# A ViT tower on one core: the attention's output product from float32 operands, an earlier start of expert 1's scores, and another cut of the expert loop

## The chip, the core and the metric

The kernel is one program on one core of a Trainium2 chip. The core has TensorE (PE) for matrix products, VectorE (DVE), ScalarE (ACT) and GpSimd (POOL) for elementwise work, SyncE (SP) as the issuer of most transfers, and 16 DMA engines. The engines run their own instruction streams and wait for each other on semaphores. PE writes to PSUM, eight banks of 2 KB for each of 128 partitions. The metric is the device time of one execution in microseconds (us), the median of several runs. The operands are float32 in memory.

## What is computed

Cut from the reference; `B` is 32 images, 36 patches each, 2 special tokens, width 256, 8 heads of 64, 8 experts with hidden width 512.

```python
h = tok_layernorm(concat(cls, patchify(x) @ W + b) + pos) * gamma + beta   # 32 x 37 x 256
h = concat(cls_tok, h)                                                     # 32 x 38 x 256
# attention, on layernorm(h): a decaying scan over the tokens
q, k, v = x @ Wq + bq, x @ Wk + bk, x @ Wv + bv
decay = sigmoid(alpha)
attn = softmax_over_heads(sum_d(q * k) / 8)
state = decay * state + (1 - decay) * attn * v          # over the tokens
out = (q * states + sigmoid(q * aug_param)) @ Wo + bo
h = h + layernorm(out) * ln_scale + ln_bias
# experts, on layernorm(h), flattened to xt
scores = softmax(xt @ wg)
top_scores, sel = top_k(scores.T, 1024)                 # each expert takes its 1024 best of 1216 tokens
routed = xt[sel] * top_scores
routed_out = (silu(routed @ w1) * (routed @ w3)) @ w2   # per expert
h = h + scatter_add(routed_out)
```

## The kernel before

**Tiles.** The 1152 patch tokens are nine slots of 128, and the special tokens are slot 0, with two columns. They are worked on in three chunks c = 0, 1, 2 of three slots (chunk 0 with the special slot as well, four slots). The inner width of 512 is four channel blocks m = 0 to 3.

**Precision.** Most products are done with every operand cut into a float16 high half and a float16 low half (what is left over). A product is then three float16 matmuls (`cut_products`, L1252 to L1260: high x high, high x low, low x high). ACT makes high halves, DVE low halves. Expert 0's chunks 0 and 1 are called lean: there both operands are taken in float32, and the program has one matmul for each product (L1352, L1417).

**The front** is written as four lists of stages, one for each engine (`PE_ORDER`, `ACT_ORDER`, `DVE_ORDER`, `POOL_ORDER`, L357 to L370), and each engine works its list off in order. The last digits of a name are the chunk and, where there is one, the channel block. F is a piece of the patch embedding (F210 is chunk 2, piece 1, slot 0 of the chunk: nine matmuls of 256 columns and one that adds the position), T the transposes to channels by tokens, q, k, v the projections, Q on DVE the product q x k, S the heads' logits, L their softmax, A the transpose of the attention weights, V their spread over the channels. R on DVE (L1180 to L1192) is the scan for one channel block: U, the scan, the product with q, and the addition of the tanh that ACT made (L790), which gives the gated states `qk` in float32. P is the cut of the gated states: ACT L806 makes `oTh`, DVE L1196 makes `oTl`. U3 is the same for Wo (ACT L749, DVE L849). O on PE is the product with Wo (L1554): for each slot of the chunk three float16 matmuls with 256 columns, on top of bo (L1549); forty such slot-products over all chunks and channel blocks. On DVE O takes the statistics, N and Z apply the second layer norm and the residual; POOL makes the reciprocal roots, and adds ln_bias to H (POOL's T, L623). G transposes the normed tokens to `y2T`, M is the router's product, K and G (on ACT, DVE) its softmax, which gives the scores SC. X scales the tokens by expert 0's scores and transposes them. H and D are expert 0's hidden products and down products by tile; the last part of down for chunk 0 is the special tokens' (L1371, sixteen products of two columns). I and J cut expert 0's and 1's weights (ACT L828, DVE L849).

**After the front** comes the search for each expert's 1024th score: ten rounds, one beside each hidden block n from n = 8 on (n counts blocks: expert x 12 + chunk x 4 + m). A round is seven small operations on DVE (L1018 to L1038) and ten matmuls on PE (L1275).

**Expert 1's tokens** are scaled by raw scores: PE transposes SC (L1598), ACT copies it to `rows` (L831), SP writes it to DRAM and reads it back broadcast over the partitions (L532 to L537), POOL multiplies (six operations, L632), ACT and DVE cut the result (L692 and L849) beside the blocks that `token_pieces` names. From expert 2 on the scores carry the selection, and all experts from 2 on are summed in PSUM without a break. Experts 0 and 1 (`RAW` = 2) are summed one at a time; DVE adds each tile to `OUT`, weighted by whether the expert keeps the token (L950, L953). Before expert 2's first sums five zero products of 512 columns (`zero_sums`, L1321) open the banks, and PE waits until DVE has read all sums of expert 1 (L1617).

**Experts** run chunk by chunk: four hidden blocks, then the down product of the chunk before. A block is two groups of six float16 matmuls (gate, up), ACT's silu (L700), DVE's product (L1047), ACT's high half (L710) and DVE's low half (L1055). Experts 2 to 5 run in a hardware loop, the others as straight code (`units`).

**Buffers.** Wo is staged in `wst`, in the half where expert 1's weights go later (L517 with par 1); `sB`, where the broadcast scores land, overlays `q0`, the even chunks' q and gated states.

## Time and profile before

| | us |
|---|---|
| median of 3 runs | 450.16 (448.73 to 456.99) |
| the profiled execution | 450.18 |
| its span in the trace | 448.4 |
| PE busy | 412.4 |
| DVE busy | 308.7 |
| ACT busy | 189.1 |
| POOL busy | 98.5 |

The span is the stretch in which the engines work. Busy is the time in which at least one instruction of the engine runs; a matmul's record covers its way through the array, and the next can start before it ends. A product from float32 operands is one matmul in the program and stands in the trace as two records. In the rows below, what stands in square brackets is the idle time of the engine before the instruction and what ended it.

### The profile page before, as it was taken

The page shows a single profiled execution, that of the slowest core. Times are in us where ns is not written, and L with a number is a line of the kernel's source. Part 1 is how long each engine was busy: PE and PEld are TensorE (multiplying, and loading weights), DVE is VectorE, ACT ScalarE, POOL GpSimd, SP SyncE. Part 2 cuts the span into 40 slices and gives each one's busy share as a digit, 9 for nine tenths or more (in the row PEclk, how much of TensorE's full clock was granted, in tenths as well). Part 3 has the DMA queues.
Part 4 walks back from the last instruction along what each step waited for, and adds up shares of the span by engine and source line. Part 5 has one row for each costly group of instructions (what it writes and reads, how often), then busy time and mean ns, then how long its engine had stood idle before and what let it go on. Part 6 is the DMA issues. An engine that isn't in the chain of part 4 may idle for free.

```text
span 448.4 us, 8051 instructions
## 1 busy us (share of the span) xinstructions
PE 412.4 (92%) x2972; PEld 286.0 (64%) x2972; DVE 308.7 (69%) x656; ACT 189.1 (42%) x368; POOL 98.5 (22%) x100
## 2 busy tenths in 40 slices
PE   6869998998878997899889999999999999999995
PEld 5747666575466663556556666767767776776664
DVE  4997799976966679976986665664674583663363
ACT  5457664664355644332424334333433433443321
POOL 1253210300202005040661232152062060100000
PEclk9989999979989997999999999999999999999999
DMA  8900060000000023003450050040032000000002
GB/s 274 407 15 1 20 263 1 1 1 0 0 1 1 1 72 127 1 1 83 169 193 1 2 194 1 1 189 6 0 113 80 0 0 0 1 0 2 0 37 77
DMA packets 7742, 26.24 MB, mean 59 GB/s; under 512 B 2030, under 2 KB 2510, under 8 KB 6558
## 3 DMA queue, kind: packets, MB, share of 16 engines
q1 hardware_dynamic: 7678, 25.82, 15.6%
q8 instruction: 20, 0.33, 0.3%
q14 instruction: 12, 0.10, 0.1%
q0 software_dynamic: 32, 0.00, 0.0%
HBM read 24.50 MB, written 1.32 MB: 58 GB/s over the span
## 4 chain that ended last, share of the span: by engine, by line
PE 67%; DVE 22%; issue 4%; ACT 4%; DMA 1%; SPq 1%; POOL 0%; DVEq 0%; ACTq 0%
PE bank L1257 19%; PE bank L1258 19%; PE bank L1259 19%; PE bank L1417 3%; PE bank L1352 2%; DVE front_weights L1055 2%; DVE front L1047 2%; DVE front L849 2%; DVE front L1185 2%; DVE front L1187 1%; DMA front<-xT 1%; DVE stats L857 1%; PE bank L1508 1%; DVE front L1192 1%; DVE front L1196 1%
## 5 line engine op out<-in xcount | busy, mean ns | idle before, releaser
L1047 DVE SCALAR_TENSOR_TENSOR front<-bank,front 128x384 f32<-128x384 f32 (+1 forms) x88 | 48.7, 554 | 75.9 <-PE bank L1259 74.0
L710 ACT ACTIVATE front_weights<-front 128x384 f16<-128x384 f32 (+1 forms) x88 | 46.1, 523 | 98.4 <-DVE front L1047 98.4
L1257 PE MATMUL bank<-front,wh 128*128 128x384 f16 (+1 forms) x240 | 79.1, 330 | 4.9 <-issue 2.0
L700 ACT ACTIVATE front<-bank 128x384 f32<-128x384 f32 (+1 forms) x96 | 46.1, 480 | 82.5 <-PE bank L1259 71.3
L1258 PE MATMUL bank<-front,wh 128*128 128x384 f16 (+1 forms) x240 | 79.2, 330 | 0.0
L1259 PE MATMUL bank<-front,wl 128*128 128x384 f16 (+1 forms) x240 | 78.9, 329 | 0.0
L632 POOL TENSOR_TENSOR odd_chunk<-y2T,front 128x384 f32<-128x384 f32 (+1 forms) x42 | 50.7, 1238 | 106.0 <-DMA front<-raw_rows_sp 38.5
L1257 PE MATMUL bank<-wh,front_weights 128*128 128x256 f16 x264 | 72.0, 273 | 1.8 <-DVE front L950 1.2
L1055 DVE TENSOR_TENSOR front_weights<-front,front_weights 128x384 f16<-128x384 f32 (+1 forms) x88 | 60.5, 687 | 18.8 <-ACT front_weights L710 18.1
L1259 PE MATMUL bank<-wh,front_weights 128*128 128x256 f16 x264 | 72.0, 273 | 0.0
L1258 PE MATMUL bank<-wl,front_weights 128*128 128x256 f16 x264 | 72.0, 273 | 0.0
L1257 PEld LDWEIGHTS bank<-front,wh 128*128 128x128 f16 x240 | 23.3, 97 | 21.8 <-issue 4.8
L1257 PE MATMUL bank<-odd_chunk,wh 128*128 128x384 f16 x112 | 36.5, 326 | 0.0
L1259 PE MATMUL bank<-odd_chunk,wl 128*128 128x384 f16 x112 | 36.5, 326 | 0.0
L1258 PE MATMUL bank<-odd_chunk,wh 128*128 128x384 f16 x112 | 36.5, 326 | 0.0
L849 DVE SCALAR_TENSOR_TENSOR wl<-wst,wh 128x512 f16<-128x512 f32 x48 | 35.4, 744 | 0.0
L1259 PEld LDWEIGHTS bank<-front,wl 128*128 128x128 f16 x240 | 23.6, 98 | 16.4 <-issue 0.9
L1257 PE MATMUL bank<-front_weights,front 128*128 128x256 f16 x94 | 27.4, 292 | 6.9 <-DVE front L1196 3.8
L1258 PEld LDWEIGHTS bank<-front,wh 128*128 128x128 f16 x240 | 23.5, 98 | 14.6 <-issue 0.5
L612 POOL TENSOR_SCALAR wh<-wst 128x3072 f16<-128x3072 f32 x6 | 16.5, 2753 | 61.3 <-PE bank L1259 61.3
L1257 PEld LDWEIGHTS bank<-wh,front_weights 128*128 128x128 f16 x264 | 25.8, 98 | 6.2 <-issue 1.4
L1258 PEld LDWEIGHTS bank<-wl,front_weights 128*128 128x128 f16 x264 | 25.8, 98 | 4.0
(217 smaller groups left out, 722.3 us busy)
## 6 DMA issues: line engine op xcount, KB each, us to landing
wst<-w SPq DMA_DIRECT2D x8, 1024.0 KB, 5.2
wst<-w SPq DMA_DIRECT2D x8, 512.0 KB, 6.4
front<-score_rows SPq DMA_DIRECT2D x6, 576.0 KB, 6.3
front<-xT SPq DMA_DIRECT2D x4, 576.0 KB, 8.3
wst<-wqkv SPq DMA_DIRECT2D x1, 1536.0 KB, 13.8
front<-xT SPq DMA_DIRECT2D x3, 384.0 KB, 4.9
out_patch<-front SPq DMA_DIRECT2D x3, 384.0 KB, 2.4
wst<-tok_w SPq DMA_DIRECT2D x3, 256.0 KB, 3.8
```

Of the source, the lines that this page charges most:

```text
L612: G.tensor_scalar(wh[:, par], wst[:, par], SW, 0.0, ALU.mult, ALU.add).then_inc(ew_hi, 1)
L632: ins = G.tensor_tensor(X32[:, k, a:a + w], y2T[:, k, a:a + w], sB[:, par, a:a + w], ALU.mult)
L700: A.activation(sg[:, m % 2, 0:w], hidden_bank(static, e, i, 0)[:, 0:w], ACT.Silu, scale=1.0 if is_lean(e, c) else 1.0 / (SXS * SW)).then_i ...
L710: A.activation(Hh[:, (par + c) % 2, m, 0:w], Tt[:, m % 2, 0:w], ACT.Copy).then_inc(h_hi, 1)
L849: return V.scalar_tensor_tensor(out=out, in0=src, scalar=scale, in1=hi, op0=ALU.mult, op1=ALU.subtract)
L1047: V.scalar_tensor_tensor(out=Tf[:, c, m, 0:w] if is_lean(e, c) else Tt[:, m % 2, 0:w], in0=hidden_bank(static, e, i, 1)[:, 0:w], scalar=ST ...
L1055: V.tensor_tensor(Hl[:, (par + c) % 2, m, 0:w], Tt[:, m % 2, 0:w], Hh[:, (par + c) % 2, m, 0:w], ALU.subtract).then_inc(h_lo, 1)
L1185: steps.then(V.tensor_tensor_scan(STt[:, a:a + B * SEG], DEC[:, a:a + B * SEG], U[:, a:a + B * SEG], 0.0, ALU.mult, ALU.add))
L1257: mm(out, ah, bh, start=start and i == 0, stop=False, skip_group_check=free)
L1258: mm(out, ah, bl, start=False, stop=False, skip_group_check=free)
L1259: ins = mm(out, al, bh, start=False, stop=stop and i == len(pairs) - 1, skip_group_check=free)
L1417: ins = mm(hidden_bank(static, e, i, which)[:, 0:w], w13_of(wst, par, which, k, m), lean[c][:, k, 0:w], start=k == 0, stop=k == EK - 1)
```

## The change

- The gated states and Wo go to the product in float32 (new L1576). Stages P and U3 are gone from ACT and DVE, with their buffers. The scale `SO` becomes 1/128, so that 2 x the output comes out, and the norm's epsilon follows it.
- `PE_ORDER`: F210 and F211 come earlier. O10 stands between the first two slots of the router's product M0 (now m0) and the rest. A2 stands before O11. The third down tile D02 stands before O23. The special tokens' part of down is a stage D03 behind X21. X20 and X21 stand before D10 to D12. X11 has a bank of its own.
- On ACT the tanh of v23 is a stage w23 of its own behind X01. On POOL the third bias addition T2 stands behind O1.
- **Early scores**: a stage Y1 transposes the scores of slots 0 to 6 before H10. SP writes and reads them back on their own, and POOL scales chunks 0 and 1 of expert 1 (X0, X1) before the last chunk's scores are there. ACT and DVE cut them beside blocks 8 and 9 instead of 10 and 11, chunk 2 beside block 14 instead of 12.
- SP loads expert 1's weights only when the last Wo product has read Wo.
- **Expert 2** is straight code, the loop runs over experts 3 to 6. Its first sums open their banks by themselves, each when DVE has read expert 1's sum there. The zero products are gone. DVE's sums of expert 1 move from blocks 22, 23, 24 and 28 to blocks 25 to 33; four low halves of expert 2's weights move from blocks 18 to 21 to later ones.
- At n = 19 ACT copies the score rows before it makes the block's high half.
- The last chunk's sums wait for single tiles, and the output leaves in pieces of 3, 2, 2 and 2 tiles with the special tokens' output behind the first.

```diff
-SX, SW, SY, SO, SXS, ST_ = 64.0, 256.0, 256.0, 64.0, 1024.0, 16.0
+SX, SW, SY, SO, SXS, ST_ = 64.0, 256.0, 256.0, 1.0 / 128.0, 1024.0, 16.0
...
-                   H01 H02 V22 H03 O20 D00 V23 D01 G10 O21 G11 O22 M1 O23 D02 X10 X11 H10 H11 H12 G20 H13 G21 M2 D10 D11
...
-        POOL_ORDER = "A0 C0 A1 T0 C1 A2 T1 C2 T2 O0 Z0 O1 Z1 O2 Z2".split()
...
+                   H01 H02 V22 H03 O20 D00 V23 D01 G10 O21 G11 O22 M1 D02 O23 X10 X11 Y1 H10 H11 G20 H12 G21 M2 H13
...
+        POOL_ORDER = "A0 C0 A1 T0 C1 A2 T1 C2 O0 Z0 O1 T2 Z1 O2 Z2 X0 X1".split()
...
+                    e, par = pair * 2 + (RAW + 1 + i), (RAW + 1 + i) % 2
                     unit(e, par, 1)
...
             if static and e < RAW:
-                pieces = {10: [(1, 0), (1, 1)], 11: [(1, 2), (1, 3)]}.get(i, [])
-                return [(0, 4), (0, 5)] if (e, i) == (1, 0) else pieces
+                first = {8: [(1, 0), (1, 1)], 9: [(1, 2), (1, 3)]}
+                second = {2: [(0, 4), (0, 5)], 10: [(1, 0), (1, 1)], 11: [(1, 2), (1, 3)]}
+                return (second if e else first).get(i, [])
...
-            return bank[4 if (c, k) == (NCH - 1, 1) else 7]
+            return bank[{(1, 1): 6, (2, 1): 4}.get((c, k), 7)]
...
+            sp.wait_ge(wo_mm, SLOTS)
             load_expert(1, 1)
...
-            sp.wait_ge(raw_ready, 2)
-            sp.dma_start(raw_rows.rearrange("e (s n) -> s e n", n=P), rows[0:TILES * NEXP, 0, :]
-                         ).then_inc(rows_out, 16)
+            raw_tiles = raw_rows.rearrange("e (s n) -> s e n", n=P)
+            sp.wait_ge(early_ready, 2)
+            sp.dma_start(raw_tiles[0:EARLY], rows[0:EARLY * NEXP, 0, :]).then_inc(rows_out, 16)
             sp.dma_start(raw_rows_sp, rows_sp[:]).then_inc(rows_out, 16)
             sp.wait_ge(rows_out, 32)
-            sp.dma_start(sB[:, 1, NSP:], raw_rows[1:2, :].to_broadcast([P, T])).then_inc(sB_in[1], 16)
-            sp.dma_start(sB[:, 1, 0:NSP], raw_rows_sp[1:2, :].to_broadcast([P, NSP])).then_inc(sB_in[1], 16)
+            sp.wait_ge(o_ready, MK * NCH)
+            sp.dma_start(sB[:, 1, NSP:NSP + EARLY * P], raw_rows[1:2, 0:EARLY * P].to_broadcast([P, EARLY * P])
+                         ).then_inc(early_in, 16)
+            sp.dma_start(sB[:, 1, 0:NSP], raw_rows_sp[1:2, :].to_broadcast([P, NSP])).then_inc(early_in, 16)
+            sp.wait_ge(raw_ready, 1)
...
-                sp.dma_start(out_patch[:, 3 * i:3 * i + 3], OUT[:, 3 * i:3 * i + 3]).then_inc(out_done, 16)
+            sp.wait_ge(out_ready, OUT_PIECES[0][1])
+            sp.dma_start(out_patch[:, 0:OUT_PIECES[0][1]], OUT[:, 0:OUT_PIECES[0][1]]).then_inc(out_done, 16)
             sp.wait_ge(osp_ready, 1)
             sp.dma_start(out_spec, osp).then_inc(out_done, 16)
-            sp.wait_ge(out_done, 16 * (1 + TILES // 3))
+            for a, b in OUT_PIECES[1:]:
+                sp.wait_ge(out_ready, b)
+                sp.dma_start(out_patch[:, a:b], OUT[:, a:b]).then_inc(out_done, 16)
...
                                     lnb.unsqueeze(1).to_broadcast([P, ns, E]), ALU.add).then_inc(bias_in, 1)
+                elif stage[0] == "X":
+                    pool.wait_ge(y2T_ready, EK * (c + 1))
+                    pool.wait_ge(wo_mm, SLOTS)
+                    pool.wait_ge(early_in, 32)
+                    scaled_chunk(1, c)
...
-                hidden_hi(e, par, c, m)
                 if static and n == 19:
...
                                  ACT.Copy).then_inc(asp_ready, 1)
+                hidden_hi(e, par, c, m)
...
+                elif stage == "Y1":
+                    act.wait_ge(early_mm, 1)
+                    A.activation(rows[0:EARLY * NEXP, 0, :], bank[7][0:EARLY * NEXP, 0:P], ACT.Copy
+                                 ).then_inc(early_ready, 1)
+                    A.activation(rows_sp[:], bank[7][0:NEXP, P:P + NSP], ACT.Copy).then_inc(early_ready, 1)
...
-                if i in (0, 3, 5):
+                if e is None and i in (5, 7):
+                    dve.wait_ge(last_mm, {5: 1, 7: TPC}[i])
+                    steps.wait()
+                elif i in (0, 3, 5):
...
-                               (1, {22: (0, 2), 23: (2, 3), 24: (3, 5), 28: (5, 9)})):
+                               (1, {25: (0, 2), 26: (2, 3), 29: (3, 4), 30: (4, 5), 31: (5, 6), 32: (6, 7), 33: (7, 9)})):
...
-                    if 6 <= i:
-                        if i == 6:
-                            dve.wait_ge(ew_hi, e + 4)
-                            if static and e == 1:
-                                dve.wait_ge(ew_lo, 12)
-                        weights_lo(1 - par, i - 6)
+                    first = static and e == 1
+                    if i == (8 if first else 6):
+                        dve.wait_ge(ew_hi, e + 4)
+                        if first:
+                            dve.wait_ge(ew_lo, 12)
+                    for piece in ({8: (0,), 9: (1,), 10: (2, 3), 11: (4, 5)}.get(i, ()) if first else
+                                  (i - 6,) if 6 <= i else ()):
+                        weights_lo(1 - par, piece)
...
-                    V.scalar_tensor_tensor(out=qk[:, m, 0:w], in0=th[:, m, 0:w], scalar=SO / 2, in1=qk[:, m, 0:w],
-                                           op0=ALU.mult, op1=ALU.add).then_inc(o_ready, 1)
-                elif stage[0] == "P":
-                    dve.wait_ge(o_hi, n + 1)
-                    V.scalar_tensor_tensor(out=oTl[:, m, 0:w], in0=qk[:, m, 0:w], scalar=SO / 2, in1=oTh[:, m, 0:w],
-                                           op0=ALU.add, op1=ALU.subtract).then_inc(o_lo, 1)
+                    V.scalar_tensor_tensor(out=qk[:, m, 0:w], in0=th[:, m, 0:w], scalar=1.0, in1=qk[:, m, 0:w],
+                                           op0=ALU.add, op1=ALU.add).then_inc(o_ready, 1)
...
-                if static and e < RAW:
+                if static and e <= RAW:
...
-                    pe.wait_ge(o_lo, n + 1)
+                    pe.wait_ge(o_ready, n + 1)
                     for i, s in enumerate(sl):
                         a, _ = slot_cols(s, c)
-                        ins = cut_products(wo_out(i), [((oTh[:, m, a:a + P], oTl[:, m, a:a + P]),
-                                                        (owh[:, m * E:(m + 1) * E], owl[:, m * E:(m + 1) * E]))],
-                                           start=False, stop=m == MK - 1, free=True)
+                        ins = mm(wo_out(i), qk_[par][:, m, a:a + P], ow[:, m * E:(m + 1) * E], start=False,
+                                 stop=m == MK - 1, skip_group_check=True)
                         if m == MK - 1:
                             ins.then_inc(wo_mm, 1)
...
+                    elif c == 1:
+                        pe.wait_ge(t_ready, HK)
...
-                        pe.wait_ge(y2T_ready, EK * NCH)
+                        pe.wait_ge(y2T_ready, EK * (c + 1))
...
-                if isinstance(e, int) and (e, c) == (RAW, 0):
-                    pe.wait_ge(sums_read, RAW * (TILES + 1))
-                    zero_sums(range(5))
```

**Where the order changes on PE, before the first hidden product of chunk 1.** Before, from the middle of O23 (its last four matmuls) to the specials of down; `front_weights` holds the float16 Wo and the hidden values, `front` the cut gated states:

```order
L1259 MATMUL bank<-front_weights,front 128x256
L1257 MATMUL bank<-front_weights,front 128x256
L1258 MATMUL bank<-front_weights,front 128x256
L1259 MATMUL bank<-front_weights,front 128x256
L1352 MATMUL bank<-wst,front_weights 128x256 [waits qk_ready,q_read,t_ready]
L1352 MATMUL bank<-wst,front_weights 128x256 x3
L1369 MATMUL bank<-zero 128x2
L1371 MATMUL bank<-front_weights,wst 128x2 x4
L1369 MATMUL bank<-zero 128x2
L1371 MATMUL bank<-front_weights,wst 128x2 x4
```

After, from D02 to Y1; L1361 is the down product, L1576 the product with Wo, L1629 are X10 and X11, L1611 and L1613 are Y1:

```order
L1361 MATMUL bank<-wst,front_weights 128x256 [waits qk_ready,q_read,t_ready]
L1361 MATMUL bank<-wst,front_weights 128x256 x3
L1576 MATMUL bank<-wst,front 128x256 [waits o_ready]
L1576 MATMUL bank<-wst,front 128x256 x2
L1629 MATMUL bank<-k,Y 128x128 [waits xs_hi,gate_sub,x0_scaled,y2T_ready,yT_lo]
L1629 MATMUL bank<-k,Y 128x128 [waits x0_scaled] x2
L1629 MATMUL bank<-k,Y 128x128 [waits x0_scaled,y2T_ready]
L1629 MATMUL bank<-k,Y 128x128 [waits x0_scaled] x2
L1611 MATMUL bank<-k,SC 48x128 [waits xs_hi,gate_sub,sc_ready,y2T_ready,yT_lo]
L1613 MATMUL bank<-k,SC 8x2
L1437 MATMUL bank<-odd_chunk,wst 128x384 [waits silu_ready,xs_hi,ew_in0]
```

The down tile has moved ahead of the last product with Wo, the specials (L1369, L1371) are no longer here, and the product waits for `o_ready`, the gated states themselves.

**On DVE, the last two scans of chunk 2.** Before; L1180, L1185, L1187, L1192 are one scan, L1196 the low half of the gated states:

```order
L1192 SCALAR_TENSOR_TENSOR front<-front 128x384 [waits act_step,th_ready,dve_step]
L1196 SCALAR_TENSOR_TENSOR front<-front 128x384 [waits o_hi] x2
L1180 TENSOR_TENSOR front<-bank,front 128x32x12 [waits aB_mm]
L1185 SCALAR_TENSOR_TENSOR front<-front 128x416 [waits u_ready,dve_step]
L1187 SCALAR_TENSOR_TENSOR front<-front 128x32x12 [waits dve_step]
L1192 SCALAR_TENSOR_TENSOR front<-front 128x384 [waits act_step,th_ready,dve_step]
L1196 SCALAR_TENSOR_TENSOR front<-front 128x384 [waits o_hi]
```

After, the same scans (L1200 to L1212):

```order
L1212 SCALAR_TENSOR_TENSOR front<-front 128x384 [waits act_step,th_ready,dve_step]
L1200 TENSOR_TENSOR front<-bank,front 128x32x12 [waits aB_mm]
L1205 SCALAR_TENSOR_TENSOR front<-front 128x416 [waits u_ready,dve_step]
L1207 SCALAR_TENSOR_TENSOR front<-front 128x32x12 [waits dve_step]
L1212 SCALAR_TENSOR_TENSOR front<-front 128x384 [waits act_step,th_ready,dve_step]
L884 TENSOR_REDUCE mx<-bank 128x3 [waits gate_mm]
```

The waits for `o_hi`, ACT's high half, and the low halves are gone; one scan follows the other.

**On DVE, search block 8.** Before; L1047 is the hidden product, L1018 to L1038 the search round, L1055 the low half:

```order
L1047 SCALAR_TENSOR_TENSOR front<-bank,front 128x384 [waits silu_ready,u_mm]
L1018 TENSOR_TENSOR ahead_of<-lo,cand 128x56 [waits dve_step]
L1027 TENSOR_SCALAR fl<-bank 128x56 [waits count_mm]
L1032 TENSOR_REDUCE inc<-fl 128x8 [waits flags_read]
L1034 TENSOR_TENSOR mid<-ahead_of,inc 128x56 [waits dve_step]
L1012 TENSOR_TENSOR ge<-SC,mid 128x7x10x8 [waits dve_step]
L1038 TENSOR_TENSOR lo<-lo,inc 128x8
L1055 TENSOR_TENSOR front_weights<-front,front_weights 128x384 [waits h_hi]
```

After (L1069, L1040 to L1060, L1077); L868 is the low half of expert 1's tokens:

```order
L1069 SCALAR_TENSOR_TENSOR front<-bank,front 128x384 [waits silu_ready,u_mm]
L1040 TENSOR_TENSOR ahead_of<-lo,cand 128x56 [waits dve_step]
L1049 TENSOR_SCALAR fl<-bank 128x56 [waits count_mm]
L1054 TENSOR_REDUCE inc<-fl 128x8 [waits flags_read]
L1056 TENSOR_TENSOR mid<-ahead_of,inc 128x56 [waits dve_step]
L1034 TENSOR_TENSOR ge<-SC,mid 128x7x10x8 [waits dve_step]
L1060 TENSOR_TENSOR lo<-lo,inc 128x8
L868 SCALAR_TENSOR_TENSOR front<-odd_chunk,front 128x386 [waits xs_hi] x2
L1077 TENSOR_TENSOR front_weights<-front,front_weights 128x384 [waits h_hi]
```

The two token halves of chunk 0 now stand in block 8; before they stood in block 10.

## Rows read from the trace of the kernel before

**Rows 1.** The page: busy time of PE, share of the span, instructions.

```profile
PE 412.4 (92%) x2972; PEld 286.0 (64%) x2972; DVE 308.7 (69%) x656; ACT 189.1 (42%) x368; POOL 98.5 (22%) x100
```

**Rows 2.** Stages: length, busy and instructions of each engine, granted clock, DMA share, GB/s.

```profile
28.00:53.00 25.00, 24.15 (x159) 16.77 (x158) 19.61 (x51) 15.60 (x29) 9.40 (x13) 0.93 0.00 1
53.00:92.00 39.00, 36.65 (x256) 24.10 (x255) 36.13 (x77) 22.03 (x40) 6.39 (x7) 1.00 0.21 82
92.00:141.00 49.00, 41.89 (x221) 29.00 (x221) 37.17 (x91) 22.19 (x40) 5.76 (x10) 0.90 0.00 1
141.00:161.00 20.00, 19.00 (x86) 13.28 (x85) 10.91 (x24) 11.76 (x20) 0.64 (x3) 1.00 0.00 1
161.00:190.00 29.00, 24.12 (x201) 14.29 (x200) 26.73 (x71) 11.95 (x26) 6.60 (x6) 0.88 0.23 78
190.00:237.00 47.00, 40.84 (x331) 27.35 (x330) 36.05 (x83) 14.33 (x32) 21.81 (x18) 1.00 0.29 106
237.00:429.00 192.00, 192.00 (x1451) 134.29 (x1450) 111.29 (x188) 72.37 (x159) 41.33 (x29) 1.00 0.09 35
```

**Rows 3.** Timeline of PE: start, time, what, idle before; three places.

```profile
27.25 0.22 PE L1481 MATMUL bank<-k,Y 2*128 2x2 f32 x1 [2.84 <-ACT Y L755]
...
103.36 0.27 PE L1258 MATMUL bank<-front_weights,front 128*128 128x256 f16 x1
103.47 0.27 PE L1259 MATMUL bank<-front_weights,front 128*128 128x256 f16 x1
...
121.89 1.99 PE L1352 MATMUL bank<-wst,front_weights 128*128 128x256 f32 x8 [0.36 <-DVE front_weights L1047]
```

**Rows 4.** Groups of DVE in 53 to 141 us: count, busy, mean, idle before.

```profile
L1196 DVE SCALAR_TENSOR_TENSOR front<-front 128x386 f16<-128x386 f32 (+1 forms) x8 | 4.4, 556 | 3.3 <-ACT front L806 3.3
...
L1196 DVE SCALAR_TENSOR_TENSOR front<-odd_chunk,front 128x384 f16<-128x384 f32 x4 | 2.2, 555 | 2.9 <-ACT front L806 2.9
```

**Rows 5.** Timelines of POOL and of DVE: the third bias addition and its neighbour.

```profile
57.66 2.21 POOL L623 TENSOR_TENSOR H<-H,vec 128x768 f32<-128x768 f32 x1 [7.46 <-ACT Y L755]
...
58.36 1.93 DVE L1192 SCALAR_TENSOR_TENSOR front<-front 128x386 f32<-128x386 f32 x1
64.02 0.56 DVE L1192 SCALAR_TENSOR_TENSOR front<-front 128x386 f32<-128x386 f32 x1
```

**Rows 6.** Timeline from the last scan to the first hidden product of chunk 1.

```profile
130.51 0.56 DVE L1192 SCALAR_TENSOR_TENSOR front<-front 128x384 f32<-128x384 f32 x1
...
136.46 1.03 PE L1371 MATMUL bank<-front_weights,wst 128*128 128x2 f32 x8
...
140.71 1.53 PE L1417 MATMUL bank<-odd_chunk,wst 128*128 128x384 f32 x4 [0.63 <-issue]
```

**Rows 7.** Timelines of POOL and DVE in the search: expert 1's scaling, search operations.

```profile
168.26 6.60 POOL L632 TENSOR_TENSOR odd_chunk<-y2T,front 128x386 f32<-128x386 f32 x6 [26.46 <-DMA front<-raw_rows_sp]
...
163.16 0.56 DVE L1047 SCALAR_TENSOR_TENSOR front<-bank,front 128x384 f32<-128x384 f32 x1 [1.45 <-ACT front L700]
...
170.19 1.32 DVE L1012 TENSOR_TENSOR ge<-SC,mid 128x560 f16<-128x560 f32 x1
...
187.38 0.55 DVE L1047 SCALAR_TENSOR_TENSOR front<-bank,front 128x386 f32<-128x386 f32 x1
...
188.75 0.74 DVE L1012 TENSOR_TENSOR ge<-SC,mid 128x560 f16<-128x560 f32 x1
189.41 0.16 DVE L1038 TENSOR_TENSOR lo<-lo,inc 128x8 int32<-128x8 int32 x1
189.49 0.55 DVE L1055 TENSOR_TENSOR front_weights<-front,front_weights 128x386 f16<-128x386 f32 x1
```

**Rows 8.** Timeline of PE before expert 2 and behind its first chunk.

```profile
221.65 0.32 PE L1257 MATMUL bank<-front,wh 128*128 128x386 f16 x1 [1.95 <-DVE front_weights L930]
...
235.94 1.25 PE L1321 MATMUL bank<-k,zero 128*128 128x512 f16 x5 [1.76 <-DVE front L953]
```

**Rows 9.** Timeline of the end: the last sums and the transfer issues.

```profile
443.99 1.42 DVE L956 SCALAR_TENSOR_TENSOR front<-bank,front 128x256 f32<-128x256 f32 x4 [3.53 <-PE bank L1259]
...
445.82 0.44 SPq L575 DMA_DIRECT2D out_spec<-odd_chunk x1
```

218 lines of the change are left out of this document (116 added, 102 removed).

## The prediction

> **What bounds the kernel now.** I read the page first, then the busy time by stages, then the timelines of the stages in which TensorE (PE) is not full. The page says that PE is busy for 412.4 of 448.4 us [rows 1], which looks like a kernel with nothing left but PE work. The table by stages [rows 2] corrects that. From 237 to 429 us, in the loop over the experts, PE is busy for all of 192 us: only PE work taken away would shorten it, and this change takes none there. Before 237 us no stage but 141 to 161 is like that. A lone matmul counts as busy for its whole 0.27 us, while the next one in a row starts 0.11 us after it [rows 3], so busy time hides idle time. I count the matmuls of a stage by their start-to-start spacing instead: 0.109 us for 256 float16 columns, hence 0.163 for 384; 0.229 for one float32 record of 256 columns (1.99 us for eight, less the last one's 0.38, by seven), hence 0.34 for 384; about 0.1 for the tiny ones. The stage of 53 to 92 us holds 128 float16 matmuls of 384 columns, 52 of 256 and 76 small: 20.9 + 5.7 + 7.5 = 34.1 us of work in 39. In 92 to 141 us: 33 float32 records of 384 columns, 78 float16 and 24 float32 of 256, 6 float16 of 384 and 80 small: 11.2 + 8.5 + 5.5 + 1.0 + 8 = 34.2 in 49. In 141 to 161 us: 31 float32 records of 384, 24 of 256, 31 small: 10.5 + 5.5 + 3.1 = 19.1 in 20. So 53 to 92 is bound by VectorE (DVE, busy 36.1 of 39) with PE close behind, 92 to 141 by latencies that pass between DVE, ScalarE (ACT) and PE, with the granted clock down to 0.90, and 141 to 161 by PE. From 161 to 190 us DVE is busy for 26.7 of 29 with PE behind, from 190 to 237 PE has some 7 us of gaps in sum (below).
>
> **The change, part by part.**
>
> *The Wo product in float32.* The program has 40 slot-products: 4 channel blocks by 10 slots. Now each is three float16 matmuls of 256 columns, 0.327 us. One float32 product of this shape is what the lean expert's down product already is: four of them are the eight records of the row at 121.89, so one costs two records, 0.457 us [rows 3]. PE pays 0.13 us each, 2.1 us for the 16 in 53 to 92 and 3.1 for the 24 in 92 to 141: 5.2 us more, nothing saved on PE. Taken away are twelve ACT halves, twelve DVE halves and the two halves of Wo. A DVE half lasts 0.556 but takes 0.47 of DVE's time back to back; DVE was idle for 3.3 + 2.9 us before them, waiting for the ACT half [rows 4].
> The Trainium skill's page "FP8 and Floating Point Precision" (TensorE Precision Notes) says that true FP32 takes four passes. By it one product is an estimated 4 x 0.109 = 0.44 us and the 40 cost 4.4 us more; the row's 0.457 agrees, and makes it 5.2.
>
> *53 to 92 us.* DVE loses six halves, 2.8 us, and its addition of the sequence at 58.36, which took 1.93 us while GpSimd (POOL) ran the bias addition T2 beside it [rows 5], where its twin takes 0.56: T2 now stands behind the next statistics. That is 4.2 us of DVE. But PE's work rises to 36.2 of the 39, so at most 2.8 can come, and two engines with nearly equal work wait for each other. I take -1.8, with +2.1 (DVE's gain all lost) and -2.8 as ends.
>
> *Before 53 us.* PE is idle for 2.84 us before the first transposes [rows 3]. F210, ten matmuls of 256 columns, is put in that gap: 1.1 us leave the later part. I take -1.2 with the Wo halves, between 0 and -2.
>
> *92 to 141 us.* From the last gated states (130.51 + 0.56) to the first hidden product of chunk 1 at 140.71 it now takes 9.6 us [rows 6]: ACT half, DVE half, Wo product (at the low clock), the third down tile, sixteen tiny special products from 136.46, then the transposes X10 and X11, which shared one bank. After: the down tile stands before the last Wo product, the specials (1.9 us) behind X21, X11 has its own bank. What remains is the gate's softmax about 1.5, the scaling of Y 1.3, transpose, copy, transpose 1.4 and the copy of the scores 0.4: 4.6 us, so -5.0. Before that the DVE sequence drops five more halves (2.4) and the wait of 2.9 for ACT, but the moved bias addition now slows DVE here (+1.4), and PE's +3.1 fills gaps. PE's new work is 34.2 + 3.1 - 1.9 = 35.4, so the stage can't fall under 36, -13. Of 5.0 + 2.4 + 2.9 - 1.4 = 8.9 I take -8.0; ends -4 and -12.
>
> *141 to 161 us.* PE is full here, so the specials' 1.9 and the early transposes' 0.3 are paid in full: +2.2. POOL now scales expert 1's first two chunks here or soon after (four of its six operations, 4.4 us). With POOL active a DVE operation such as the one at 170.19 took 1.32 us where its like takes 0.74 [rows 7]. DVE is busy for 10.9 of 20, which covers it; without that cover it costs 2 us more. Ends +2 and +4.5. Expert 1's weights are now loaded only when the last Wo product has read Wo, some 8 us before they are converted.
> The skill's "GPSIMD Engine Reference" (table at the head, SBUF interfaces) says that POOL contends with DVE instructions with two SBUF inputs; rows 5 and 7 agree, since the slowed ones are of that kind.
>
> *161 to 190 us.* DVE sets the pace with the search. From 163.16 to 190.0 it takes 26.8 us for eight units (a unit is one block m). Undisturbed a unit is 2.57 (from 187.38 to 189.49 + 0.47) and six token halves add 2.8: 23.4. The difference is POOL's 6.6 us run beside it and the wait for its result [rows 7]. Only two of POOL's six operations stay, 2.2 us, and the token halves come two units earlier because their scores are there. Some 1.2 of stretch remain, so -2.2; ACT's table load goes under the new order of H13 before X20, -0.8. Together -3.0, ends -1 and -4.
>
> *190 to 237 us.* Expert 2's first sums open the banks by themselves: PE's wait of 1.76 and the five zero products of 512 columns, 1.1, are gone [rows 8]. The wait of 1.95 at 221.65 is for the rank copy, behind five sums of expert 1 that move into expert 2; I take all of it but 0.3, since POOL's contention stays. -4.5, ends -2.8 (the first two alone) and -6.
>
> *The loop.* Expert 2 leaves it and expert 6 enters. The same products; +0 to +0.5 for the sums of expert 1 that DVE now does beside it, with three banks of cover.
>
> *The end.* Four sums, 1.42 us, stand behind the last product and out_spec is issued last, at 445.82 [rows 9]. Now two sums stand behind it, and the last transfer is the smaller one: -1.0.
>
> Sum: -1.2 - 1.8 - 8.0 + 2.2 - 3.0 - 4.5 - 1.0 = -17.3. The profiled execution took 450.18 us, equal to the median of 450.16, so 432.9, rounded to **433**.
>
> **The rivals.** (1) *The gains come as above*: 0.60, 426 to 439. (2) *PE becomes the bound of the front.* Each Wo product in float32 lengthens PE, and half of what DVE drops returns as PE waits being filled. For it: PE's counted work is 34.1 of 39 before the change. Against it: 92 to 141 has 15 us of room. With only 0 in 53 to 92 and -4 in 92 to 141: 433 + 1.8 + 4 = 439, and with 161 to 237 at their weak ends 443. Chance 0.24, most of it on the near side. (3) *The clock.* PE's granted clock is 0.93, 0.90 and 0.88 in the stages where it waits [rows 2], that is some 1.8 + 4.9 + 3.5 us of cycles. If denser work keeps it at 1.00, up to 7 us more come: 426, or 422 where the other ends help. Chance 0.12. (4) *Slower.* POOL's early scaling collides with the DVE halves that the hidden products of chunk 1 wait for. PE is full there, so each us is paid; if all 4.4 us double DVE's time that is +4.4, and it decides only if the front also gives back nothing: +5.2 for the Wo products, +2.2 moved, +4.4, against -1.0 and -2.8 elsewhere: 458. Chance 0.04; the row's ACT waits of 6.2 us speak against it.
>
> **How the numbers follow.** A measurement of this kernel tells about 2% (9 us) from no change, so faster means under 441.2. Case 1 and 3 lie under it, case 2 for about six parts in ten: 0.60 + 0.12 + 0.14 = 0.86 faster, 0.11 the same, 0.03 slower. The range of 424 to 442 leaves out about 0.06 below and 0.10 above.
>
> **What would show it.** In the profile after: no ACT or DVE halves between the gated states and the Wo product; forty Wo products at 0.457 apiece; the stage up to the first hidden product of chunk 1 ends near 130 us instead of 141; POOL's scaling in two runs, four operations and two; eight search units in about 24.5 us; no idle before expert 2's second chunk; 3 us from the last product to the end of the outputs. I am wrong if PE idles as much as before in 92 to 141 (another latency took the halves' place, ACT's order with the moved tanh w23 being the first suspect), or if DVE's operations around 135 to 145 are stretched while PE waits.

## The result, and the profile after the change

The changed kernel takes 444.49 us (median of 4 executions, 443.54 to 444.66) beside 449.69 for the kernel before: a ratio of 0.989 (95% interval 0.986 to 0.991). Three more times, each against its own runs of the kernel before, the ratio was 0.982, 0.987 and 0.985. So about 1.1 to 1.8% came, 5 to 8 us, where 17 were forecast. That is less than the 9 us (2%) which the prediction took as the least that a measurement of this kernel can tell from no change, and 444.49 lies above the forecast range of 424 to 442.

The head of the profile page after it (busy time, share and count of instructions of each engine; then the 40 slices of PE and of its granted clock), to be held against [rows 1]:

```profile
span 442.6 us, 7946 instructions
PE 417.7 (94%) x2928; PEld 289.7 (65%) x2928; DVE 299.4 (68%) x643; ACT 181.9 (41%) x356; POOL 99.7 (23%) x99
PE   6979999998998996998899999999999999999996
PEclk9988899998999899999999999999999999999999
```

The span fell by 5.8 us, DVE's busy time by 9.3, and PE's rose by 5.3. Where the 5.8 us are is seen when both traces are cut at the same five events, not at the same times: the first transpose of Y (PE), the first gated states of the program (R00), the last of chunk 1 (R13), the last of all (R23), the copy of the raw scores (raw). Table by windows (length, then PE, PEld, DVE, ACT, POOL busy with counts, granted clock, DMA), four stretches of the kernel before and then of the changed one:

```profile
27.25:58.36 31.11, 29.99 (x196) 19.90 (x196) 24.88 (x60) 20.17 (x37) 10.85 (x14) 0.95 0.10 37
58.36:103.73 45.37, 42.24 (x285) 29.35 (x284) 40.13 (x88) 24.76 (x46) 5.68 (x7) 0.92 0.11 46
103.73:130.51 26.78, 23.71 (x116) 15.03 (x113) 20.88 (x43) 10.88 (x17) 3.77 (x6) 1.00 0.00 1
130.51:161.10 30.59, 26.32 (x127) 19.20 (x128) 18.80 (x50) 16.64 (x29) 2.62 (x6) 0.94 0.00 1
```

```profile
29.18:61.91 32.73, 31.67 (x186) 20.14 (x186) 22.34 (x59) 19.45 (x36) 9.87 (x13) 0.85 0.14 50
61.91:104.90 42.99, 42.07 (x259) 29.29 (x257) 35.82 (x82) 20.85 (x37) 4.25 (x6) 1.00 0.00 1
104.90:129.15 24.25, 22.99 (x82) 14.32 (x82) 19.18 (x40) 8.64 (x14) 5.55 (x7) 0.93 0.00 0
129.15:163.16 34.01, 31.11 (x148) 22.63 (x147) 21.00 (x49) 17.75 (x32) 8.26 (x10) 0.95 0.17 60
```

The whole front, first transpose to raw scores, takes 133.85 us before and 133.98 after. PE's idle time in it (length less busy) fell from 11.6 to 6.1 us, and PE's busy time rose by as much, from 122.3 to 127.8. Single traces of this stretch scatter, mostly with the granted clock: three more executions of the changed kernel that were profiled take 133.4, 130.9 and 133.7 us with 6.3 to 6.6 idle, and a kernel with the front of before (`sums_only`, below) takes 134.4 with 11.3 idle. So the fall of the idle time stands well clear of the scatter, and the front's length is the same within 1 to 3 us. Outside the front: the first transpose comes 1.9 us later; from the raw copy to the eighth search unit's end 3.0 us are gained (2.8 of them in the eight units); to the first gated block of expert 2's second chunk 3.8; the loop costs 0.1 more; the end gives 1.2. In sum +1.9 + 0.1 - 3.0 - 3.8 + 0.1 - 1.2 = -5.9, the 5.8 that the span shows.

### The profile page after: what moved, and what is told of

Same layout as the page of the kernel before. It is cut to its first block, busy times and chain, and to the rows that moved or that the text cites. A ratio compares the mean times of both kernels' runs of the same rounds, so it can differ in the third digit from the quotient of the medians.

```text
span 442.6 us, 7946 instructions
## 1 busy us (share of the span) xinstructions
PE 417.7 (94%) x2928; PEld 289.7 (65%) x2928; DVE 299.4 (68%) x643; ACT 181.9 (41%) x356; POOL 99.7 (23%) x99
## 4 chain that ended last, share of the span: by engine, by line
PE 76%; DVE 15%; ACT 3%; issue 3%; POOL 1%; DMA 1%; DVEq 0%; SPq 0%; ACTq 0%
PE bank L1271 20%; PE bank L1272 20%; PE bank L1273 20%; PE bank L1576 3%; PE bank L1437 3%; PE bank L1361 2%; DVE stats L876 2%; DVE front_weights L1077 2%; DVE front L1069 2%; PE bank L1530 1%; PE bank L1604 1%; DVE front L868 1%; DVE H L1229 1%; PE bank L1503 1%; ACT Y L777 1%
## 5 line engine op out<-in xcount | busy, mean ns | idle before, releaser
L1069 DVE SCALAR_TENSOR_TENSOR front<-bank,front 128x384 f32<-128x384 f32 (+1 forms) x88 | 48.7, 554 | 77.7 <-PE bank L1273 77.3
L1271 PE MATMUL bank<-front,wh 128*128 128x384 f16 (+1 forms) x240 | 78.1, 325 | 1.9 <-DVE front L1069 1.9
L1272 PE MATMUL bank<-front,wh 128*128 128x384 f16 (+1 forms) x240 | 78.2, 326 | 0.0
L1273 PE MATMUL bank<-front,wl 128*128 128x384 f16 (+1 forms) x240 | 77.9, 324 | 0.0
L1077 DVE TENSOR_TENSOR front_weights<-front,front_weights 128x384 f16<-128x384 f32 (+1 forms) x88 | 59.0, 670 | 18.1 <-ACT front_weights L727 17.7
L868 DVE SCALAR_TENSOR_TENSOR wl<-wst,wh 128x512 f16<-128x512 f32 x48 | 37.2, 790 | 0.0
L606 POOL TENSOR_SCALAR var_eps<-mean 128x3 f32<-128x3 f32 (+1 forms) x12 | 5.2, 430 | 108.5 <-DVE mean L879 108.4
```

What stands on the lines that cost most here:

```text
L868: return V.scalar_tensor_tensor(out=out, in0=src, scalar=scale, in1=hi, op0=ALU.mult, op1=ALU.subtract)
L1069: V.scalar_tensor_tensor(out=Tf[:, c, m, 0:w] if is_lean(e, c) else Tt[:, m % 2, 0:w], in0=hidden_bank(static, e, i, 1)[:, 0:w], scalar=ST ...
L1077: V.tensor_tensor(Hl[:, (par + c) % 2, m, 0:w], Tt[:, m % 2, 0:w], Hh[:, (par + c) % 2, m, 0:w], ALU.subtract).then_inc(h_lo, 1)
L1271: mm(out, ah, bh, start=start and i == 0, stop=False, skip_group_check=free)
L1272: mm(out, ah, bl, start=False, stop=False, skip_group_check=free)
L1273: ins = mm(out, al, bh, start=False, stop=stop and i == len(pairs) - 1, skip_group_check=free)
```

## The experiments

Each kernel ran six to twelve times against the kernel before on its chip. Ratios are to the kernel before, with their 95% intervals. The changed kernel itself, unedited:

> The changed kernel once more, unedited, as the base for the other runs of this chip. All theories: 444.5 us, 5 under the kernel before.

It gave 442.81 us, ratio 0.982 (0.977 to 0.986); on two other chips 444.39, 0.987 (0.983 to 0.990), and 444.48, 0.985 (0.980 to 0.990). On the chip of `wo_half`, `tile_back`, `tiles_late` and `pool_late` it did not run; these four are compared through their ratios to the kernel before. The spread between executions of this kernel is large for the question, 438.6 to 445.1 us of span, and it is the clock: over its 22 executions span and mean granted clock go together (correlation -0.90, 3.7 us for 0.01 of clock). Differences under some 2 us in the medians are therefore read from traces, between events, where stretches without a dip of the clock agree to 0.1 us. Two traces can be compared in a stretch where their granted clocks are the same.

### One part alone, in the kernel before

Only expert 2's sums are moved out of the loop:

```diff
-                if isinstance(e, int) and (e, c) == (RAW, 0):
-                    pe.wait_ge(sums_read, RAW * (TILES + 1))
-                    zero_sums(range(5))
...
-            for j in range(2, NCH * RAW + 1):
+            for j in range(2, NCH * (RAW + 1) + 1):
```

> The kernel before, with expert 2's sums opened outside the loop alone (the five zero products and the reading of all sums ahead of them gone). Theory A: the waits of 1.76 and part of 1.95 us and the 1.1 us of zero products go: 2.8 to 3.5 us gained, 446 to 447. Theory B: VectorE is the bound of 205 to 237 us, and the sums of expert 1 that move into expert 2 come back as waits there: under 1.5 us gained, 448 to 449.5.

Measured: 447.58 us, ratio 0.993 (0.990 to 0.996), so 3.1 us gained, theory A. PE's longest waits behind the raw copy, before (first four) and with this edit:

```profile
PE bank L1257 <- issue: 2.0, 1, 2.0
PE bank L1257 <- DVE front_weights L930: 1.9, 1, 1.9
PE bank L1321 <- DVE front L953: 1.8, 1, 1.8
PE bank L1257 <- DVE front L950: 1.2, 1, 1.2
...
PE bank L1255 <- DVE front L849: 2.0, 1, 2.0
PE bank L1255 <- DVE front_weights L930: 1.9, 1, 1.9
PE bank L1255 <- DVE front L950: 1.2, 1, 1.2
```

The wait of 1.8 for the sums (L1321) is gone; that of 1.9 for the rank copy stays.

The second part alone is the float32 Wo product:

```diff
-                        ins = cut_products(wo_out(i), [((oTh[:, m, a:a + P], oTl[:, m, a:a + P]),
-                                                        (owh[:, m * E:(m + 1) * E], owl[:, m * E:(m + 1) * E]))],
-                                           start=False, stop=m == MK - 1, free=True)
+                        ins = mm(wo_out(i), qk_[par][:, m, a:a + P], ow[:, m * E:(m + 1) * E], start=False,
+                                 stop=m == MK - 1, skip_group_check=True)
```

> The kernel before, with the Wo product alone in float32 (twelve halves on ScalarE and VectorE and the halves of Wo gone, expert 1's weights loaded behind the last Wo product), every order table otherwise as before. Theory A: the latencies behind the gated states shrink and TensorE's 5.2 us of longer products fill its gaps in 92 to 141 us: about 5 us gained, 444 to 446. Theory B: TensorE becomes the bound of the front, its longer products eat what the other engines drop: 448 to 451. Theory C: the weights of expert 1, which now land later, are waited for: slower than 451.

Measured: 451.89 us, ratio 1.002 (0.999 to 1.005): no gain, theory B. By its events R00 to R13 take 1.0 us longer than before (46.4), R13 to R23 3.4 less (23.4), and R23 to the raw copy gives back 1.9 (32.5), each at the clock of before within 0.01. The front's idle time is 6.8 us.

### One part undone, in the changed kernel

The float16 halves come back (the edit above in reverse, with the twelve P stages on ACT and DVE and U3; everything else of the change stays):

> The changed kernel with the Wo product as it was: twelve float16 halves on ScalarE and twelve on VectorE, the halves of Wo, three float16 matmuls for one product, expert 1's weights loaded as early as before; all the rest of the change stays. Theory A (TensorE is the bound of the front, so the float32 product gives with one hand what it takes with the other, as it did in the kernel before, +0.8 us): within 1.5 us of the unedited kernel, 442.5 to 445.5. Theory B (the forecast's step: without the halves' latencies about 8 us are saved between the first scan and the first hidden product of chunk 1, less 5.2 of TensorE's work that fill gaps): 448 or more.

Measured: 443.57 us, ratio 0.984 (0.979 to 0.988), beside 444.48 and 0.985 of the unedited kernel on the same chip. Theory A. Its front, cut at the same events:

```profile
28.70:59.35 30.65, 29.11 (x186) 19.11 (x186) 23.33 (x59) 20.17 (x37) 9.87 (x13) 0.94 0.11 37
59.35:101.45 42.10, 39.62 (x284) 27.37 (x282) 38.72 (x89) 24.33 (x44) 4.17 (x6) 1.00 0.12 50
101.45:128.76 27.31, 23.52 (x95) 14.00 (x95) 21.70 (x44) 10.76 (x18) 5.22 (x7) 0.94 0.00 1
128.76:161.68 32.92, 30.02 (x150) 21.50 (x149) 20.50 (x50) 18.35 (x33) 7.75 (x10) 0.95 0.04 13
```

The halves and their latencies are there and PE idles for 10.7 us instead of 6.1 to 6.6; but PE is busy for 122.3 us instead of 124.6 to 127.8 in the four traces of the changed kernel, and the front takes 133.0 us, between theirs. From R00 on the clocks are the same stage by stage as in the table of the changed kernel (1.00, 0.94 and 0.93, 0.95), so there the stages can be compared: with the halves R00 to R13 is 0.9 us shorter, R13 to R23 3.1 longer, R23 to the raw copy 1.1 shorter. The float32 product turned PE's waiting into PE's work, and what it leaves, 1.1 us in its favour by these stages and 0.9 against it by the medians, can't be told from nothing.

The direct test of PE as the bound halves the product:

```diff
-                        ins = mm(wo_out(i), qk_[par][:, m, a:a + P], ow[:, m * E:(m + 1) * E], start=False,
+                        ins = mm(wo_out(i)[:, 0:P], qk_[par][:, m, a:a + P], ow[:, m * E:m * E + P], start=False,
```

> The changed kernel, whose Wo products compute columns 0 to 127 of 256 only: it leaves half of the Wo product out, 40 times 0.23 us of TensorE's work, 5.5 us of it in chunks 1 and 2 and 3.7 in chunk 0, and touches no other engine. Theory A: TensorE has become the bound of 60 to 136 us: most of the 9.2 us comes back, at least 4: 436 to 440. Theory B: the latencies on VectorE and ScalarE bound it and the longer products only fill gaps: under 1.5 us, 441.5 or more.

Measured: 438.93 us, ratio 0.975 (0.970 to 0.979), 3.9 to 5.6 us less than the changed kernel took on the other chips. Three products last 0.63 us less than in the changed kernel (first row there, second here), so 8.4 us of work are left out rather than the expected 9.2. Below them stand the four stretches of this kernel's front:

```profile
128.02 1.46 PE L1576 MATMUL bank<-wst,front 128*128 128x256 f32 x6
...
122.50 0.83 PE L1576 MATMUL bank<-wst,front 128*128 128x128 f32 x6
...
29.05:59.45 30.40, 28.98 (x186) 19.02 (x186) 22.29 (x58) 19.47 (x36) 9.89 (x13) 0.94 0.14 53
59.45:98.92 39.47, 37.08 (x259) 26.24 (x257) 35.50 (x81) 20.88 (x37) 4.25 (x6) 1.00 0.00 1
98.92:122.64 23.72, 21.83 (x87) 13.77 (x87) 19.10 (x39) 8.65 (x14) 5.57 (x7) 0.93 0.00 1
122.64:155.29 32.65, 29.68 (x144) 21.13 (x143) 21.13 (x49) 17.75 (x31) 8.20 (x10) 0.95 0.18 62
```

The front takes 126.2 us instead of 134.0, but 2.3 of this difference lie in the first stretch, which holds no Wo product and ran at 0.94 of the clock here and at 0.85 there. In the other three, at equal clocks, 5.4 us are gained of the 8.4 left out. R00 to R13 holds 25 of the forty products and gives 3.5 of 5.3 us, R13 to R23 holds 9 and gives 0.5 of 1.9, and the last stretch holds 6 and gives all of its 1.3. The rest comes back as idle time (8.7 us instead of 6.1). So PE is the main bound from R00 to R13 and behind R23, and hardly between them. Theory A holds, with about two thirds of the work on PE paid, not all of it.

The early scaling undone:

```diff
                     pool.wait_ge(early_in, 32)
+                    pool.wait_ge(sB_in[1], 16)
...
-                first = {8: [(1, 0), (1, 1)], 9: [(1, 2), (1, 3)]}
-                second = {2: [(0, 4), (0, 5)], 10: [(1, 0), (1, 1)], 11: [(1, 2), (1, 3)]}
+                first = {10: [(1, 0), (1, 1)], 11: [(1, 2), (1, 3)]}
+                second = {0: [(0, 4), (0, 5)], 10: [(1, 0), (1, 1)], 11: [(1, 2), (1, 3)]}
```

> The changed kernel, but GpSimd scales all three chunks of expert 1 only when all raw scores are back (about 170 us), and the token halves of chunk 0 stand two search units later, as before the change. Only the early scores' use is undone. Theory A: the early scaling is worth what the traces differ by between the raw copy and the end of the search (30.6 us before, 27.6 after): 3 us slower than the unedited kernel, 446 to 447. Theory B: the stage was shortened by the other edits in it, and the six operations beside the search cost VectorE only what they cost it at 146 us: within 1 us of the unedited kernel.

Measured: 447.06 us, ratio 0.991 (0.988 to 0.994), 2.7 us more than the unedited kernel on the same chip: theory A. POOL in the undone kernel (first row) and in the changed one (the other two), start, duration, operation, count and the wait before it:

```profile
170.52 6.60 POOL L625 TENSOR_TENSOR odd_chunk<-y2T,front 128x386 f32<-128x386 f32 x6 [26.14 <-DMA front<-raw_rows]
...
145.67 5.02 POOL L625 TENSOR_TENSOR odd_chunk<-y2T,front 128x386 f32<-128x386 f32 x4 [2.60 <-DMA front<-raw_rows_sp]
169.90 2.32 POOL L625 TENSOR_TENSOR odd_chunk<-y2T,front 128x384 f32<-128x384 f32 x2 [19.20 <-DMA front<-raw_rows]
```

Beside the run of six, DVE's comparison takes 1.31 us instead of 0.74 and its halves 1.69 for two instead of 1.02:

```profile
169.36 0.74 DVE L1035 TENSOR_TENSOR ge<-SC,mid 128x560 f16<-128x560 f32 x1
172.46 1.31 DVE L1035 TENSOR_TENSOR ge<-SC,mid 128x560 f16<-128x560 f32 x1
174.58 1.69 DVE L869 SCALAR_TENSOR_TENSOR front<-odd_chunk,front 128x386 f16<-128x386 f32 x2
179.56 1.02 DVE L869 SCALAR_TENSOR_TENSOR front<-odd_chunk,front 128x384 f16<-128x384 f32 x2
```

From DVE's product of block n = 8 to that of n = 16 it takes 30.35 us, as the kernel before does (30.25); the changed one takes 27.45. So the sums (3.1) and the early scores (2.7) make 5.8 of the 5 to 8 us that the four measurements of the changed kernel give. The end gives 1.2 by the trace; it was not undone by itself. For the float32 product with all reorderings of the front some 1 us is left at most, which these runs can't tell from nothing.

### The orders that the change set

The start as it was:

```diff
-        PE_ORDER = """F20 F210 T00 T01 F211 Q00 F212 Q01
+        PE_ORDER = """F20 T00 T01 F210 Q00 F211 Q01 F212
...
-        DVE_ORDER = """F10 A0 F11 B0 F20 C0 F21 A1 W1 W0
+        DVE_ORDER = """F10 A0 F11 B0 F20 C0 A1 W1 F21 W0
```

> The changed kernel, but F21 and F210 to F212 stand where they stood before the change. In the changed kernel's trace the first transpose comes 1.9 us later than before and the first scan 3.6 us later. Theory A: the pixel half F21 (1.36 us on VectorE) runs beside GpSimd's norm of chunk 0, holds its first operation (1.40 us instead of 0.23), and the granted clock then stays low for longer: with the old order the norm's operation takes 0.2 again, the first scan comes at 56 to 57, and the whole is 2 to 3.5 us shorter, about 442. Theory B: the start differs from one execution to the next (the early matmuls ran at 0.42 instead of 0.27 us) and the order has no part in it: no change within 0.5 us, 444.5.

Measured: 443.09 us, ratio 0.984 (0.980 to 0.988), no different from 442.81. The delay that theory A names is there, its worth is not. The changed kernel, DVE's half and POOL's first operation of the norm of chunk 0, and then POOL's in the restored order:

```profile
25.36 1.36 DVE L868 SCALAR_TENSOR_TENSOR front<-front 128x1152 f16<-128x1152 f32 x1
25.41 1.40 POOL L606 TENSOR_SCALAR var_eps<-mean 128x4 f32<-128x4 f32 x1 [5.44 <-DVE mean L879]
...
24.82 0.23 POOL L606 TENSOR_SCALAR var_eps<-mean 128x4 f32<-128x4 f32 x1 [5.44 <-DVE mean L879]
```

POOL's tiny operation lasts as long as DVE's half beside it, and the first transpose stands at 27.44 instead of 28.45 to 29.9 (twelve traces with the changed start). The last gated states come 1.3 us earlier than in the unedited twin (126.65 and 127.97), but the raw copy does not (162.36 and 162.01): a dip of the clock fell into 144 to 153 us here.

The down tile behind the last Wo product again, and then this tile and D01 moved further back:

```diff
-                   H01 H02 V22 H03 O20 D00 V23 D01 G10 O21 G11 O22 M1 D02 O23 X10
+                   H01 H02 V22 H03 O20 D00 V23 D01 G10 O21 G11 O22 M1 O23 D02 X10
```

> The changed kernel, but the down tile D02 stands behind the last Wo product O23 again, as before the change. Theory A: TensorE is full from 111 to 134 us, so the last gated states (128 to 129 us) no longer set when O23 runs, TensorE's backlog does; each us of TensorE work ahead of O23 delays the chain O23, norm of chunk 2, second norm, GpSimd, ScalarE, transposes G20, scores, for which TensorE then waits in 140 to 150 us. Moving the 1.83 us of D02 behind O23 starts this chain 1.8 us earlier while the first hidden product of chunk 1 stays where it is: the score copy comes 1.5 to 2.5 us earlier, the whole takes 440.5 to 441.5. Theory B (the step of the forecast): the tile covers the wait for the gated states, and with it behind O23 the first hidden product comes 1.8 us later: 444.5 to 446.

Measured: 443.9 us, ratio 0.986 (0.982 to 0.990). PE around O23 (L1576), the scores M1 (L1604) and the tile (L1361), in the changed kernel and with the edit, and ACT's normalised Y of chunk 2 of either:

```profile
130.94 1.40 PE L1604 MATMUL bank<-k,y2T 128*128 128x8 f32 x12
132.20 1.97 PE L1361 MATMUL bank<-wst,front_weights 128*128 128x256 f32 x8
134.01 1.46 PE L1576 MATMUL bank<-wst,front 128*128 128x256 f32 x6
143.11 1.58 ACT L777 ACTIVATE Y<-H,shift,rstd 128x256 f32<-128x256 f32 x3 [3.64 <-POOL shift L611]
143.85 0.73 PE L1591 MATMUL bank<-k,Y 128*128 128x128 f32 x2 [1.03 <-ACT Y L777]
...
128.07 1.40 PE L1604 MATMUL bank<-k,y2T 128*128 128x8 f32 x12
129.33 1.54 PE L1576 MATMUL bank<-wst,front 128*128 128x256 f32 x6
130.71 1.89 PE L1361 MATMUL bank<-wst,front_weights 128*128 128x256 f32 x8
138.57 1.58 ACT L777 ACTIVATE Y<-H,shift,rstd 128x256 f32<-128x256 f32 x3 [1.97 <-POOL shift L611]
153.00:157.00 4.00, 4.00 (x10) 3.19 (x11) 2.33 (x5) 0.00 (x0) 0.00 (x0) 0.50 0.00 0
```

The last gated states are ready at 129.7 in the changed kernel, and O23 starts 4.3 us later, behind PE's own queue. With the edit it starts 2.4 us behind the states (126.9 in that trace), and the first hidden product of chunk 1 is not later. The router's products of chunk 2 start 18.2 us after R23 instead of 19.9: the 1.7 us of theory A's chain. The raw copy comes 1.2 us later after R23 all the same, since 149 to 153 us ran at 0.84 and, in the last row, 153 to 157 at 0.50 of the clock. So the chain is shown, and its worth was not shown by this run alone.

> The changed kernel, with D02 behind O23 and D01 behind the first hidden product of chunk 1 (H10). Theory A (TensorE's backlog ahead of O23, idle TensorE behind H11): O23 up to 3.6 us earlier, bounded by the last gated states at 128 to 129 us, D01 fills the wait ahead of G20; 439 to 441. Theory B (latencies before H10 decide): no gain, 443 to 445.

Measured: 443.87 us, ratio 0.985 (0.980 to 0.989). D01 opens the bank that it shares with D02, so in this order D02's first sums are dropped from the output; the work is the same. PE's idle time from R13 to the raw copy stays at 4.1 us (changed kernel: 4.2): only its place changed. Theory B.

```diff
-                   ... M1 D02 O23 X10 X11 Y1 H10 ... X20 X21 D03 D10 D11 D12
+                   ... M1 D02 O23 D03 X10 X11 Y1 H10 ... X20 X21 D10 D11 D12
```

> The changed kernel, with the special products of chunk 0 (16 tiny ones, 1.9 us) right behind O23, ahead of X10, where they stood before, instead of behind X21. Theory A (the front is filled with TensorE's work from 111 us to the raw copy): their place is worth little, within 0.7 us. Theory B (the forecast's step): the first hidden product of chunk 1 comes 1.9 us later and the wait behind it stays: 1 to 2 us slower.

Measured: 444.15 us, ratio 0.984 (0.980 to 0.988), the unedited twin 444.48: theory A, nothing that can be told from the scatter.

```diff
                     pool.wait_ge(early_in, 32)
+                    pool.wait_ge(sc_ready, NCH)
```

> The changed kernel, with GpSimd's early scaling (four operations, 4.4 us alone, 5.0 us beside VectorE) held back until the scores of chunk 2 are there, at about 151 instead of 145.7 us, so that VectorE's weight halves take 0.63 us again instead of up to 1.1. Theory A: VectorE waits there anyway (2.2 + 2.0 us in 142 to 157), the stretch is covered: 442.8, within 0.7 of the unedited kernel. Theory B: the stretch is what makes the stage longer, 1.9 us are paid: about 441. Theory C: the token halves of expert 1 now wait for the late scaling: slower by 1 or more.

Measured: 444.13 us, ratio 0.986 (0.982 to 0.989), within the unedited kernel's 0.982 to 0.987 on other chips. Theory A, as far as 1 to 2 us can be told: DVE's stretched weight halves are covered.

### The clock

```diff
+                for at_, b_, count_ in (("T00", 6, 12), ("G20", 3, 24)):
+                    for _ in range(count_ if stage == at_ else 0):
+                        mm(bank[b_][:, 0:P], zero16[:], zero16[:], start=True, stop=True)
```

> The changed kernel with matmuls of zeros added where TensorE waits: 12 of 128 columns ahead of the first transpose (0.65 us into an idle 1.1) and 24 ahead of the transposes G20 (1.3 us into idle stretches of 1.0 and 0.7 with the wait behind them). In all traces of the changed kernel some stretches of 3 to 4 us run at half the clock after TensorE has waited (6.7 to 8.0 us of cycles lost between the first transpose and the raw copy), and which of them do differs from one execution to the next. Theory A: with the waits filled the clock holds, and 1.7 to 3.4 us come: 440.5 to 442.5, and the executions differ less. Theory B: the clock falls all the same (the other waits are enough): 443 to 445.

Measured: 442.58 us, ratio 0.981 (0.977 to 0.985), the unedited kernel on the same chip 444.39 and 0.987 (0.983 to 0.990). The mean clock of its six executions is 0.990 beside 0.982. It points to theory A, though the intervals overlap, so it isn't shown.

### Together

> The changed kernel with three edits at once: F21 and F210 to F212 where they stood before the change, D02 behind O23, and GpSimd's early scaling held back until the scores of chunk 2 are there. If TensorE's work bounds the front and the rest is the clock (theory A), each is worth little: 442 to 444. If they add up by the chains that they shorten (theory B: 1.2 at the start, 1.8 at O23, 0.7 by GpSimd), 439 to 440.5.

Measured: 440.58 us, ratio 0.978 (0.974 to 0.981), 3.8 us under the unedited kernel on the same chip (444.39), the intervals apart. That is theory B's side: the three edits (start, tile, scaling) together gain what none could be told to gain alone. By the traces two of them have a share: the first transpose stands at 27.39 us, and the raw copy ends 1.7 us sooner after R23, at the same clock (0.95). None shows for the scaling. With matmuls of zeros added (36 ahead of the first transpose, 24 ahead of G20):

> The version with the three edits at once, and matmuls of zeros where TensorE waits: 36 of 128 columns ahead of the first transpose (2.0 us into an idle 2.8) and 24 ahead of G20 (1.3 us). Theory A: the clock holds in more of the executions, as in the filled version: 438.5 to 440. Theory B: in front of G20 TensorE no longer waits (0.2 us), so the 1.3 us there are paid: 441 to 442.

Measured: 441.88 us, ratio 0.979 (0.973 to 0.984), in theory B's range. No better; its profiled execution shows what an undisturbed front would be, though, 128.8 us with the clock at 1.00 from the first scan on:

```profile
58.40:101.38 42.98, 42.06 (x259) 29.31 (x257) 35.84 (x81) 20.84 (x37) 4.24 (x6) 1.00 0.00 1
101.38:124.02 22.64, 21.38 (x82) 13.54 (x82) 19.19 (x40) 8.65 (x14) 5.56 (x7) 1.00 0.00 1
124.02:156.04 32.02, 30.38 (x172) 23.17 (x171) 19.53 (x49) 17.84 (x31) 7.38 (x10) 1.00 0.18 63
```

Last, the three edits with either Wo product, on one chip:

> The version with the three edits once more, unedited, as the base on this chip: 440.6 us, 0.977 to 0.979 of the kernel before.

> The three edits on the version with the float16 halves of the Wo product. Theory A (the float32 product is worth nothing, the three edits are worth 3 to 4 us with either product): 439.5 to 441.5. Theory B (D02 behind O23 pays only where TensorE's backlog holds O23 back, which the float16 products shorten, while the halves hold it back themselves): 442 to 443.

Measured: 441.28 us, ratio 0.979 (0.976 to 0.983), with float32, and 442.56, 0.982 (0.978 to 0.986), with halves. The intervals overlap; a gain of the float32 product of up to 1 us in the mended order stays open. The kernel with the three edits, at 2.1 to 2.3% under the kernel before, beats both kernels of this case.

## Why the prediction was wrong

*What bounds the front: the step that failed.* The prediction counted PE's work in 92 to 141 us as 34.2 of 49 and called the rest room. Of these 15 us [rows 2] show 7.1 as idle and 4.9 as lost clock; 3 are neither. Only idle time can be filled. It then took 8.0 of 8.9 us of DVE's and ACT's latencies as gain and let the 3.1 us by which PE's products grow there "fill gaps" for nothing (in 53 to 92 us it did set the other 2.1 against the room). The two draw on the same idle time: 11.6 us in the whole front before, 6.1 after, 5.4 less, and PE's busy time 5.6 more, of which 4.2 are the longer products (below). `wo_only` (no gain), `halves_back` (no loss) and `wo_half` (5.4 of 8.4 us) say the same three ways. The prediction's own sign of being wrong, that PE idles as much as before, did not come: the idle time fell, and the front was no shorter. That is the prediction's rival 2, given 0.24; its reason against it, "92 to 141 has 15 us of room", is the error, and even its 439 to 443 was too low, because it still left 4 us of gain in that stage.

*The product's price* was a little high. One channel block's products of chunk 1, three slots in six records, and the next work, which starts 1.30 us later:

```profile
96.26 1.46 PE L1576 MATMUL bank<-wst,odd_chunk 128*128 128x256 f32 x6
97.56 0.62 PE L1530 MATMUL bank<-k,front 128*128 128x8 f32 x5
```

That is 0.43 us for one product, not 0.457, hence 4.2 us more for the forty, not 5.2. The estimate by the Trainium skill's page "FP8 and Floating Point Precision" (TensorE Precision Notes), four passes, was 0.44, and this row agrees with it better than the row that the forecast preferred.

*53 to 92 us, -1.8.* From R00 to R13 it is -2.4, near the value by luck, since the reason is another: `halves_back`, which keeps the halves, takes 42.1 us there and the changed kernel 43.0, and the kernel before lost 3.6 us of clock in the stretch (0.92) where the changed one lost none. The other two traces with the front order of before show 0.92 and 0.93 as well, and all with the changed order 1.00, so the order decides here and not chance. Which of its moves does is open. DVE's dropped halves bought nothing.

*Before 53 us, -1.2.* Wrong in sign: +1.9 at the first transpose, some 1.5 of it the order (mean of the traces with either order). F210 in PE's gap needs F21 on DVE ahead of the statistics, and beside it POOL's norm operation lasts 1.40 us instead of 0.23. The prediction priced POOL's neighbourhood for DVE's operations and not DVE's for POOL's. The changed kernel's later start cost the whole nothing that could be measured (`start_back`).

*92 to 141 us, -8.0.* R13 to R23 gave 2.5 and R23 to the first hidden product of chunk 1 (10.2 before, 8.1 after) 2.1 of the forecast 5.0. The path of 4.6 us assumed that PE stands ready for each step; it had 4.3 us of its own queue ahead of O23.

*141 to 161 us, +2.2.* It is +5.5 (20.4 before, 25.9 after): 1.9 for the specials, which is right, 1.1 more of idle time, and 1.8 of a lower clock (1.00 before, 0.93 after); the rest isn't explained. The stage is no longer full. The hidden products of chunk 1 now run ahead of the norm of chunk 2, and PE waits for ACT's Y, for the scores and with a lower clock (0.83 and 0.74 in 149 to 157 us). What was saved ahead of the first hidden product was lost behind it.

*161 to 190 us, -3.0*: measured -2.8 in the eight units, and `no_early` returns it to 0.1 us. *POOL's contention covered*: right as far as `pool_late` can tell. *190 to 237 us, -4.5*: -3.8; the sums alone bring 3.7 of it, so the term for the rank copy's wait (1.65) was the mis-sized one: the wait is gone from the trace, and 0.1 us came of it, since PE now waits 1.9 us there for DVE's products of the blocks (L1069), which it doesn't in `sums_only`. *The loop*: +0.1. *The end, -1.0*: -1.2.

So the back half was forecast as -8.5 and gave -7.9; the front, with the start, as -8.8, and gave +2.1. The rival of a clock that recovers came in R00 to R13 alone, and was lost again elsewhere: over the whole front 7.0 us of cycles are lost before (8.6 in `sums_only`) and 8.3, 6.9, 4.8 and 7.1 in the four traces of the changed kernel (length of each stretch by what its clock lacks to 1.00). From the raw copy to block 16 the clock rose too, from 0.89 to 0.94 or 1.00, in a stage where PE has 4 to 5 us of idle time; what that is worth was not tested.

## What to carry to other kernels

When a change takes latency away and adds work to the engine that waited for it, subtract both from the same idle time: cut the trace at events, take length less busy of that engine, and gain no more than that is less the added work. Work counted by spacing leaves out time that is neither idle nor removable (of the 15 us of room, 3). Moving work ahead of a chain's first link on a full engine delays the chain even if the link's other input is late too (here 1.7 us). Where a few gaps decide the clock, compare stretches between events, and only those with the same clock: a stretch without any of the edited work made 2.3 of the 7.7 us by which two traces of the front differed.

## What the runs showed of the hardware

POOL and DVE slow each other in both directions: POOL's operation on four numbers a partition took 1.40 us beside a DVE half of 1.36, 0.23 alone; DVE's comparison took 1.31 us beside POOL's scaling, 0.74 alone. The granted clock fell to half (2.4 to 1.2 GHz) for stretches of some 3 to 7 us. In the changed kernel's front they come within a few us after PE had idled (from about 28.8, 52.7, 107.3 and 151.7 us in its profiled execution) and differ in place between executions. Idling is not all that stands before them: in the kernel before one lasts from about 94.2 to 101 us, and PE was busy for 96 to 100% of each of the ten us ahead of it. The changed kernel's spans, 438.6 to 445.1 us, go with the mean granted clock.
